# Attention of a four-layer kernel: another opening, a copy of the first keys, and low-part key products on 64 rows

## The chip, the core and the metric

The kernel runs on one core of a Trainium2 chip. A core has TensorE (matrix products, in PE rows; its weight loads in PEld rows), VectorE (DVE), ScalarE (ACT), GpSimd (POOL) and SyncE (SP, which here issues the DMAs). The metric is the device time of one execution in microseconds.

## The reference, cut to what matters

The whole program is four layers of feed-forward, attention, feed-forward, on a residual x of 1024 rows and 256 columns. The change lies in stage l2f, which runs twice and begins with a grouped-query attention, and in the attention of l0a, which shares its inner loop. For l2f the reference is:

```
h = rms(x, ln_w)                        # here behind a layer norm of the residual
q, k = rope(h @ wq, h @ wk)             # 32 query heads, 8 key heads of 64
scores = einsum('bqhd,bkhd->bhqk', q, repeat(k, 4)) / sqrt(64)
scores = where(causal, scores, -1e30)
o = einsum('bhqk,bkhd->bqhd', softmax(scores), repeat(h @ wv, 4))
x = x + o @ wo
```

The kernel rounds the operands of these products to a shorter form (fp32r) and keeps what is lost as a second, low part.

## The kernel before, in words

Each stage is a block: every engine has its own list of instructions, joined by semaphores, and a block ends when all engines have ended. `l2f` is the block `layernorm`, then the block `l2_attention`, then the feed-forward.

`layernorm` (kind "both") normalises twice in one, writes the rows, lets TensorE transpose them (L240) and ScalarE and VectorE write xnT (L276, L266); GpSimd writes a second, singly normalised copy to `acc` (L229, eight instructions).

`l2_attention` has an opening and a loop. In the opening TensorE projects eight tiles of values (L1616; each 2 x 2 instructions of 512 columns) into the score banks, then six units of queries and keys (`project`, L1434: first keys of half 0 and 1, then two pairs of heads with two halves each), one after the other through one PSUM bank `share`. A unit is rotated: ScalarE copies it (`copy_raw`, L1460), SP swaps its halves by four DMAs of 32 rows (`swap_halves`, L1467), VectorE multiplies the unit and its swapped copy by the tables (L1443, L1444), GpSimd adds (`add`, L1471). When all six are whole, ScalarE rounds six pieces (`round_piece`, L1481 for keys, L1484 for queries), and the low parts are subtracted: query pieces on GpSimd (L1500, two halves each), the second key half on GpSimd, the first on VectorE (`split_first_keys`, L1494). Values are rounded on GpSimd (L1320) and split on VectorE (L1325).

The loop goes over 8 key groups; a group has 32 units: 8 query tiles of 128 rows in the order 4, 3, 5, 2, 6, 1, 7, 0, by 4 heads. In step s TensorE makes the scores of unit s+8, transposes the probabilities of unit s+4 (L1124), multiplies those of the tile of s with the values (L1144), and has one job for the next or the last group (`PROJECT`, `OUTPUT`). For scores, `q` holds per head 64 rows of the high part and 64 rows of the low part, for odd heads the other way round; the keys stand twice, in both halves of the rows. So the product with `k[0]` (L1108) gives both query parts times the high keys in 128 rows, and the product with `k[1]` (L1112) adds both times the low keys. A tile above 3 has two blocks of up to 512 keys, in two banks. Between the two products of the last block a bf16 product adds the causal mask (L1111). VectorE takes the maximum (L1221), ScalarE the exponential (L1174), VectorE the inverse of the sum (L1233), GpSimd scales the probabilities (L1207); after the transpose ScalarE rounds (L1190) and VectorE subtracts (L1248).

The next group's pieces are rounded and split in steps 20 to 26 (`ROUND_AT`, `SPLIT_AT`). Keys of half 1 and late queries go as soon as tile 7 is scored (28 units); keys of half 0 and early queries must wait until tile 0, the last, is scored (32 units), as they overwrite what it reads. `before_scores` makes the next group's first unit wait for the low part of the keys.

`l0a` runs the same loop with 4 groups; its pieces come from tiles that DMAs have loaded (L1683 rounds, L1691 splits).

Of the kernel before, what the change touches and what calls it, by code (L numbers as in the profile page):

```python
# [21 lines left out]
P = 128  # L22
# [977 lines left out]
class GroupAttention:  # L1000
# [25 lines left out]
    def __init__(self, s, nc, ident, dv, mask, hooks):  # L1026
# [3 lines left out]
        self.k = [s.sb(f"k_part{m}", [P, T], F32R) for m in range(2)]  # L1030
        self.v = s.sb("v_parts", [P, NT, P], F32R)
# [62 lines left out]
    def pe(self, pe, groups):  # L1094
        nc = self.nc

        def scores(g, n, last):
# [6 lines left out]
            queries = self.q[:, head, qt * P:(qt + 1) * P]  # L1104
            for b in range(qt // 4 + 1):
                out = self.psS[:, n % 2, b, :]
                w = min(max((qt + 1) * P - b * HALF, 2 * P), HALF)
                nc.tensor.matmul(out[:, 0:w], queries, self.k[0][:, b * HALF:b * HALF + w], start=True, stop=False)  # L1108
                if b == qt // 4:
                    diagonal = out[:, qt % 4 * P:(qt % 4 + 1) * P]  # L1110
                    nc.tensor.matmul(diagonal, self.ident16[:], self.mask16[:], start=False, stop=False)  # L1111
                done = nc.tensor.matmul(out[:, 0:w], queries, self.k[1][:, b * HALF:b * HALF + w],  # L1112
                                        start=False, stop=True)
# [140 lines left out]
class Hooks:  # L1254


    def before_scores(self, pe, g, n):
        pass
# [17 lines left out]
class Splits(Hooks):  # L1276
# [9 lines left out]
    PIECES = ((None, 1), (0, 1), (1, 1), (None, 0), (0, 0), (1, 0))  # L1286
    ROUND_AT = {20: 0, 21: 1, 22: 2, 23: 3, 24: 4, 25: 5}
    SPLIT_AT = {21: 0, 22: 1, 23: 2, 25: 4, 26: 5}
# [6 lines left out]
    def before_scores(self, pe, g, n):  # L1295
        to, n = g + n // 32, n % 32
        if n == 0:
            pe.wait_ge(self.k_split, to + 1)
        if n in (0, 2, 4, 6):
            pe.wait_ge(self.split, 5 * to + 2 + n // 2)  # L1300
# [7 lines left out]
    def split_order(self, i):  # L1308

        return i + 1 if i < 3 else i  # L1310

    def pool_split(self, pool, to, i, before):

        pool.wait_ge(self.rounded, 6 * to + i + 1)
        before()
        self.split_piece(pool, to, i).then_inc(self.split, 1)
        pool.wait_ge(self.split, 5 * to + self.split_order(i))
# [12 lines left out]
    def split_first_keys(self, dve, to):  # L1330
        dve.wait_ge(self.rounded, 6 * to + 4)
        self.split_piece(dve, to, 3).then_inc(self.k_split, 1)


    def act_start(self, act):
        self.whole_ready(act, 0)
        for i in range(6):
            self.round_piece(0, i).then_inc(self.rounded, 1)

    def pool_start(self, pool):  # L1340
        self.round_values(0, slice(1, NT))
        self.round_values(0, slice(0, 1))
        for i in (0, 1, 2, 4, 5):
# [7 lines left out]
    def act_step(self, act, g, s, last):  # L1351
        if last or s not in self.ROUND_AT:
            return
        i = self.ROUND_AT[s]
        if i == 0:
            self.whole_ready(act, g + 1)

        act.wait_ge(self.att.scored, 32 * g + (28 if i < 3 else 32))
        self.round_piece(g + 1, i).then_inc(self.rounded, 1)
# [13 lines left out]
    def dve_step(self, dve, g, s, last):  # L1373
        if last:
            return
        if s == 23:
# [7 lines left out]
class L2Hooks(Splits):  # L1384
# [15 lines left out]
    def __init__(self, core, s):  # L1400
# [4 lines left out]
        self.wo = s.sb("w_o_group", [P, KD, D])  # L1405
        self.oT = s.sb("oT", [P, KD, P])
# [21 lines left out]
    def project(self, u):  # L1428

        which, half = u // 2, u % 2  # L1430
        at, step = (KD * D, P) if which == 0 else ((which - 1) * P, D)
        for k in range(KD):
            w = at + k * step
            done = self.nc.tensor.matmul(self.share[:], self.wp[:, w:w + P], self.hT[:, k, half * HALF:(half + 1) * HALF],  # L1434
# [1225 lines left out]
```

## Time and profile before

| | |
|---|---|
| time, median of 3 runs | 4105.12 us (4104.71 to 4109.14) |
| profiled execution | 4106.84 us, span 4104.7 us |
| TensorE busy | 3435.9 us (84%), 18336 instructions |
| TensorE weight loads | 2695.2 us (66%) |
| VectorE busy | 2468.9 us (60%) |
| ScalarE busy | 1958.3 us (48%) |
| GpSimd busy | 1650.0 us (40%) |
| mean granted clock of TensorE | 0.916 |

The shares are averages over the whole span; each stage has its own bound. l2f's attention stands at about 1030 to 1818 us and again at 2676 to 3463 us, l0a's at about 80 to 412 us. In a timeline row the columns are start, duration, engine, line, operation, what is written and read, shapes and count; in brackets stands the idle time of the engine before it and what ended it. Ends of products are modelled, so their starts are the better guide.

### The profile page before, as it was taken

The numbers are of one execution on the slowest core, as the hardware profiler recorded it, in microseconds if no ns is written. First come the engines' busy times: TensorE is split into PE (matmuls) and PEld (weight loads), VectorE is DVE, ScalarE is ACT, GpSimd is POOL, SyncE is SP. The second block draws the span as 40 slices with busy tenths as digits, with TensorE's granted clock in tenths as the row PEclk, the third lists the DMA queues.
The fourth block names the chain that finished last, engine by engine and source line by source line (L and its number), as shares of the span: only waits on it lengthen the run. The fifth ranks groups of instructions, "written<-read, shape, count | busy, mean of one in ns | idle before, by whom it ended". The sixth has DMA issues, their size and how long they took to land. (4 is left out here: it accounts for less than half of the span.)

```text
span 4104.7 us, 59374 instructions
## 1 busy us (share of the span) xinstructions
PE 3435.9 (84%) x18336; PEld 2695.2 (66%) x18336; DVE 2468.9 (60%) x4855; ACT 1958.3 (48%) x3906; POOL 1650.0 (40%) x1266
## 2 busy tenths in 40 slices
PE   5788697589588888879986888868888887998979
PEld 4566585278366666658865777636666665887868
DVE  3777554944477777775456333337777777445554
ACT  3777434333366666663332222136666666334333
POOL 1665121911466666631203333146666663221211
PEclk8999898999899999999997777779999999999989
DMA  2000231432111100003310000011110000432222
GB/s 80 17 25 2 82 108 57 138 104 77 47 27 26 28 22 22 18 23 128 111 38 5 0 0 0 10 44 28 26 29 22 22 18 19 133 107 79 98 79 78
DMA packets 81040, 202.84 MB, mean 49 GB/s; under 512 B 16923, under 2 KB 20123, under 8 KB 80662
## 3 DMA queue, kind: packets, MB, share of 16 engines
q1 hardware_dynamic: 80774, 201.26, 15.7%
q8 instruction: 63, 1.03, 0.1%
q14 instruction: 59, 0.48, 0.0%
q10 hardware_dynamic: 144, 0.07, 0.0%
HBM read 171.39 MB, written 4.69 MB: 43 GB/s over the span
## 5 line engine op out<-in xcount | busy, mean ns | idle before, releaser
L1207 POOL TENSOR_TENSOR probs<-probs,row_inverse 128x640 f32<-128x640 f32 (+7 forms) x640 | 732.9, 1146 | 640.2 <-DVE row_inverse L1233 625.8
L548 PE MATMUL psUp<-xnT_part,weights_part 128*128 128x512 f32 x3456 | 839.9, 392 | 3.3 <-POOL weights_part L522 1.3
L548 PEld LDWEIGHTS psUp<-xnT_part,weights_part 128*128 128x128 f32 x3456 | 634.2, 189 | 125.5 <-issue 3.2
L525 POOL TENSOR_TENSOR weights_part<-weights,weights_part 128x768 fp32r<-128x768 f32 x136 | 251.1, 1850 | 1025.3 <-ACT weights_part L598 1025.3
L1190 ACT ACTIVATE probsT_part<-psT 128x512 fp32r<-128x512 f32 (+1 forms) x960 | 440.3, 489 | 315.1 <-PE psT L1124 313.6
L1221 DVE TENSOR_REDUCE neg_max<-psS 128x1 f32<-128x640 f32 (+7 forms) x640 | 477.7, 746 | 177.7 <-PE psS L1112 177.5
L1108 PE MATMUL psS<-k_part,q_parts 128*128 128x512 f32 (+1 forms) x960 | 421.8, 439 | 180.8 <-DVE k_part L1494 84.5
L1248 DVE TENSOR_TENSOR probsT_part<-psT,probsT_part 128x512 fp32r<-128x512 f32 (+1 forms) x960 | 505.6, 552 | 107.8 <-ACT probsT_part L1190 91.6
L1124 PE MATMUL psT<-ident,probs 128*128 128x128 f32 x2880 | 455.2, 281 | 88.7 <-DVE probsT_part L1248 83.4
L1174 ACT ACTIVATE probs<-psS,neg_max 128x640 f32<-128x640 f32 (+7 forms) x640 | 474.3, 741 | 75.4 <-DVE neg_max L1221 70.2
L559 PEld LDWEIGHTS psDown<-weights_part,hidden_part 128*128 128x128 f32 x3456 | 460.2, 195 | 56.1 <-issue 23.3
L559 PE MATMUL psDown<-weights_part,hidden_part 128*128 128x256 f32 x3456 | 470.4, 287 | 31.2 <-DVE hidden_part L709 31.2
L1144 PE MATMUL psO<-probsT_part,v_parts 128*128 128x512 f32 x1440 | 451.6, 430 | 6.0 <-DVE probsT_part L1248 6.0
L1124 PEld LDWEIGHTS psT<-ident,probs 128*128 128x128 f32 x2880 | 331.1, 142 | 166.5 <-DVE probsT_part L1248 125.3
L694 DVE TENSOR_TENSOR prod<-psUp,silu 128x512 f32<-128x512 f32 x272 | 188.1, 691 | 368.2 <-ACT silu L609 368.2
L616 ACT ACTIVATE hidden_part<-hidden 128x512 fp32r<-128x512 f32 x296 | 187.1, 632 | 452.1 <-DVE hidden L704 422.8
L1112 PE MATMUL psS<-k_part,q_parts 128*128 128x512 f32 (+1 forms) x960 | 402.3, 419 | 0.0
L1108 PEld LDWEIGHTS psS<-k_part,q_parts 128*128 128x128 f32 x960 | 191.1, 199 | 258.7 <-issue 158.7
L709 DVE TENSOR_TENSOR hidden_part<-hidden,hidden_part 128x512 fp32r<-128x512 f32 x296 | 205.2, 693 | 209.2 <-ACT hidden_part L616 209.2
L609 ACT ACTIVATE silu<-psUp 128x512 f32<-128x512 f32 x272 | 162.3, 597 | 292.9 <-PE psUp L548 292.8
L1144 PEld LDWEIGHTS psO<-probsT_part,v_parts 128*128 128x128 f32 x1440 | 249.6, 197 | 40.8 <-issue 12.1
L1112 PEld LDWEIGHTS psS<-k_part,q_parts 128*128 128x128 f32 x960 | 200.4, 209 | 18.9 <-issue 10.0
(297 smaller groups left out, 4870.6 us busy)
## 6 DMA issues: line engine op xcount, KB each, us to landing
gates<-gate_rows SPq DMA_DIRECT2D x136, 512.0 KB, 4.0
weights<-in_l_ffn SPq DMA_DIRECT2D x148, 384.0 KB, 4.3
qk_swapped<-qk_raw SPq DMA_DIRECT2D x384, 64.0 KB, 2.0
bc_broadcast<-bc_rows SPq DMA_DIRECT2D x32, 512.0 KB, 4.7
w_group<-in_l_wgroup SPq DMA_DIRECT2D x16, 384.0 KB, 3.2
q_whole<-q_steps SPq DMA_DIRECT2D x32, 128.0 KB
w_o_group<-in_l_wo SPq DMA_DIRECT2D x16, 256.0 KB, 2.7
rope<-in_l_rope SPq DMA_DIRECT2D x2, 1024.0 KB, 6.5
```

The source lines that it names most:

```text
L525: nc.gpsimd.tensor_tensor(w[1][:, j, :], wt[:, j, :], w[0][:, j, :].bitcast(F32), ALU.subtract).then_inc(w_split, 1)
L548: last = nc.tensor.matmul(psU[:, u % 2, g, :], wp[:, j, g * D + k * P:g * D + (k + 1) * P], xp[:, k, cols(half)], start=n == 0, stop=n == ...
L559: last = nc.tensor.matmul(psD[:, t // 2, (t % 2) * D:(t % 2 + 1) * D], hp[:, u % 2, q * P:(q + 1) * P], wp[:, j, 2 * D:3 * D], start=openi ...
L1108: nc.tensor.matmul(out[:, 0:w], queries, self.k[0][:, b * HALF:b * HALF + w], start=True, stop=False)
L1112: done = nc.tensor.matmul(out[:, 0:w], queries, self.k[1][:, b * HALF:b * HALF + w], start=False, stop=True)
L1124: done = nc.tensor.transpose(self.psT[:, c % 2, (b % 4) * P:(b % 4 + 1) * P], self.p[:, n % 4, b * P:(b + 1) * P], self.ident[:])
L1144: last = nc.tensor.matmul(self.psO[:], self.v[:, b, :], self.pT[m][:, self.place(quad) + b, :, :].rearrange("p h w -> p (h w)"), start=i = ...
L1174: nc.scalar.activation(self.p[:, n % 4, 0:w], scores[:, 0:w], ACT.Exp, bias=self.negmax[:, at:at + 1], accum_out=self.rowsum[:, at:at + 1] ...
L1190: nc.scalar.activation(out, in_, ACT.Copy).then_inc(self.first[c % 2], 1)
L1207: self.nc.gpsimd.tensor_tensor(self.p[:, n % 4, 0:w], self.p[:, n % 4, 0:w], self.rinv[:, at:at + 1].to_broadcast([P, w]), ALU.mult).then_ ...
L1221: nc.vector.tensor_reduce(self.negmax[:, at:at + 1], scores[:, 0:self.blocks(n) * P], AX.X, ALU.max, negate=True).then_inc(self.maxed, 1)
L1248: nc.vector.tensor_tensor(out, in_, first.bitcast(F32), ALU.subtract).then_inc(self.emptied[c % 2], 1)
```

## The change

In `l2_attention` the norm moves into the block; queries and keys are projected first, each unit into a bank of its own; three value tiles follow, and the other five are projected in the six steps ahead of the loop. Pieces are rounded and split as soon as their unit is whole. The keys are rounded as pieces 0 and 1; a new piece, `FIRST_KEYS`, copies the first 256 keys into tiles of their own (`k0`), which tile 0 reads, and both key halves are rounded once 28 units are scored. For tiles above 3 the low keys are multiplied by the high part of the queries alone, in 64 rows: block 0 on rows 0 to 63, block 1 on rows 64 to 127. The high queries stand on one half of the rows, so SP copies the late half of the queries to the other half by four DMAs of 64 rows per group (`repeat_queries`), and the first scores of a group wait for them. The low query part times the low keys is no longer computed for these tiles. In `l0a` the keys are handled the same way; its low products stay as they are.

```diff
             queries = self.q[:, head, qt * P:(qt + 1) * P]
+            keys = self.k0 if qt == 0 else self.k
+            both = self.hooks.both_halves(head, qt) if qt >= 4 else None
             for b in range(qt // 4 + 1):
...
-                nc.tensor.matmul(out[:, 0:w], queries, self.k[0][:, b * HALF:b * HALF + w], start=True, stop=False)
+                nc.tensor.matmul(out[:, 0:w], queries, keys[0][:, b * HALF:b * HALF + w], start=True, stop=False)
...
-                done = nc.tensor.matmul(out[:, 0:w], queries, self.k[1][:, b * HALF:b * HALF + w],
-                                        start=False, stop=True)
+                if both is None:
+                    done = nc.tensor.matmul(out[:, 0:w], queries, keys[1][:, b * HALF:b * HALF + w],
+                                            start=False, stop=True)
+            if both is not None:
+                for b in range(2):
+                    w = min(max((qt + 1) * P - b * HALF, 2 * P), HALF)
+                    done = nc.tensor.matmul(self.psS[:, n % 2, b, 0:w], both[b],
+                                            keys[1][64 * b:64 * b + 64, b * HALF:b * HALF + w], start=False, stop=True)
             done.then_inc(self.scored, 1)
...
-    PIECES = ((None, 1), (0, 1), (1, 1), (None, 0), (0, 0), (1, 0))
-    ROUND_AT = {20: 0, 21: 1, 22: 2, 23: 3, 24: 4, 25: 5}
-    SPLIT_AT = {21: 0, 22: 1, 23: 2, 25: 4, 26: 5}
+    PIECES = ((None, 1), (None, 0), (0, 1), (1, 1), (0, 0), (1, 0))
+    FIRST_KEYS = len(PIECES)
+    ROUND_AT = {20: (0, 1), 21: (2,), 22: (3,), 24: (4,), 25: (5,), 26: (FIRST_KEYS,)}
+    SPLIT_AT = {21: 0, 22: 2, 23: 3, 25: 4, 26: 5, 27: FIRST_KEYS}
...
-        if s == 23:
+        if s == 21:
             self.split_first_keys(dve, g + 1)
...
+    def both_halves(self, head, qt):
+
+        cols = slice(qt * P, (qt + 1) * P)
+        late = slice(qt * P - HALF, (qt + 1) * P - HALF)
+        own = slice(64 * (head % 2), 64 * (head % 2) + 64)
+        other = slice(64 - own.start, 128 - own.start)
+        halves = [self.att.q[own, head, cols], self.again[other, head // 2, late]]
+        return halves[::-1] if head % 2 else halves
+
+    def repeat_queries(self, sp, to):
+        sp.wait_ge(self.rounded, 7 * to + 4)
+        for head in range(4):
+            own = slice(64 * (head % 2), 64 * (head % 2) + 64)
+            other = slice(64 - own.start, 128 - own.start)
+            sp.dma_start(self.again[other, head // 2, :].bitcast(F32),
+                         self.att.q[own, head, HALF:T].bitcast(F32)).then_inc(self.again_loaded, 16)
+
+    def before_scores(self, pe, g, n):
+        super().before_scores(pe, g, n)
+        if n % 32 == 0:
+            pe.wait_ge(self.again_loaded, 64 * (g + n // 32) + 64)
...
     def pe_step(self, pe, g, s, last):
+        if -6 <= s < -1:
+            self.project_values(pe, s + 9)
+        if s == -1:
+            pe.wait_ge(self.v_sb, NT)
...
+    unit_banks = [psS[:, u // 2, u % 2, :] for u in range(4)] + list(hooks.late_banks)
...
         @block.gpsimd
         def _(pool):
-            for u in range(hooks.UNITS):
+            norm.pool(pool)
+            for u in range(3):
                 hooks.add(pool, 0, u)
-            pool.wait_ge(v_sb, NT)
-            hooks.pool_start(pool)
+            hooks.pool_split(pool, 0, 0, lambda: None)
+            hooks.add(pool, 0, 3)
+            hooks.pool_split(pool, 0, 2, lambda: pool.wait_ge(hooks.whole_done, 4))
+            for u in (4, 5):
+                hooks.add(pool, 0, u)
+            for i in (3, 4, 5, hooks.FIRST_KEYS):
+                hooks.pool_split(pool, 0, i, lambda: pool.wait_ge(hooks.whole_done, 6))
             att.pool(pool, G)
...
             pe.wait_ge(hooks.wp_loaded, 16)
             for u in range(hooks.UNITS):
-                if u:
-                    pe.wait_ge(hooks.share_read, u)
-                hooks.project(u)
-            pe.wait_ge(v_sb, NT)
+                if u == 0:
+                    pe.wait_ge(even_ready, NH)
+                    pe.wait_ge(odd_ready, NH)
+                hooks.project(u, unit_banks[u])
+            pe.wait_ge(wv_loaded, 16)
+            for t in range(3):
+                hooks.project_values(pe, t)
...
+            for u in range(4):
+                raw(u)
+            round_piece(0)
+            raw(4)
+            round_piece(1)
+            raw(5)
+            round_piece(2)
+            for t in range(3):
+                hooks.copy_values(act, t)
+                round_piece(3 + t)
+            round_piece(hooks.FIRST_KEYS)
             att.act(act, G)
...
             if stage == "l2f":
-                layernorm(core, "both", "l2_ln_w")
                 l2_attention(core)
```

## Rows read from the trace of the kernel before

**Rows 1.** Windows: us, busy us of each engine (instructions), clock, DMA share, GB/s.
```profile
1097.00:1819.00 722.00, 623.38 (x3176) 452.31 (x3176) 538.42 (x1194) 468.21 (x1074) 438.39 (x381) 0.95 0.09 21
```

**Rows 2.** Waits of TensorE, 1097 to 1819: total us, times, longest.
```profile
PE psS L1108 <- DVE k_part L1494: 42.3, 8, 12.3
PE psT L1124 <- DVE probsT_part L1248: 32.4, 68, 1.2
PE psS L1108 <- ACT probs L1174: 20.5, 27, 1.2
```

**Rows 3.** Timeline, the second opening (last row: first opening): start, us, engine, line.
```profile
2676.29 0.33 SPq L157 DMA_DIRECT2D wcol<-in_l_ln_w  x1
...
2684.25 0.75 DVE L266 TENSOR_SCALAR xnT<-psT,wcol 128x512 f32<-128x512 f32 x1 [0.95 <-PE psT L240]
...
2694.11 16.32 PE L1616 MATMUL psS<-w_v,xnT 128*128 128x512 f32 x32 [9.90 <-DMA w_v<-in_l_wv]
...
2697.93 0.60 ACT L1632 ACTIVATE v_all<-psS 128x512 f32<-128x512 f32 x1 [12.99 <-PE psS L1616]
...
2733.91 0.69 DVE L1444 SCALAR_TENSOR_TENSOR rotated<-qk_swapped,rope 128x512 f32<-128x512 f32 x1 [2.46 <-DMA qk_swapped<-qk_raw]
...
2738.31 11.02 POOL L1500 TENSOR_TENSOR q_parts<-qk_whole,q_parts 64x512 fp32r<-64x512 f32 x8
...
2749.41 3.67 POOL L1207 TENSOR_TENSOR probs<-probs,row_inverse 128x640 f32<-128x640 f32 x3
...
1067.89 2.49 SPq L1467 DMA_DIRECT2D qk_swapped<-qk_raw  x4
```

**Rows 4.** Page, part 6, DMA issues: KB each, us to landing.
```profile
qk_swapped<-qk_raw SPq DMA_DIRECT2D x384, 64.0 KB, 2.0
```

**Rows 5.** Timeline, a boundary between two key groups of l2f.
```profile
1263.75 0.62 ACT L1481 ACTIVATE k_part<-qk_whole 128x512 fp32r<-128x512 f32 x1
...
1268.49 1.26 ACT L1484 ACTIVATE q_parts<-qk_whole 64x512 fp32r<-64x512 f32 x2
...
1268.91 1.25 PE L1124 MATMUL psT<-ident,probs 128*128 128x128 f32 x8 [0.53 <-DVE probsT_part L1248]
...
1269.09 2.60 POOL L1500 TENSOR_TENSOR q_parts<-qk_whole,q_parts 64x512 fp32r<-64x512 f32 x2
...
1274.44 0.79 PE L1108 MATMUL psS<-k_part,q_parts 128*128 128x512 f32 x1 [4.28 <-DVE k_part L1494]
```

**Rows 6.** Timeline, a boundary of l0a.
```profile
180.70 0.79 PE L1108 MATMUL psS<-k_part,q_parts 128*128 128x512 f32 x1 [5.19 <-DVE k_part L1691]
```

**Rows 7.** Timeline of TensorE, one unit of tile 4, full clock.
```profile
1304.03 0.39 PE L1108 MATMUL psS<-k_part,q_parts 128*128 128x512 f32 x1
1304.26 0.40 PE L1112 MATMUL psS<-k_part,q_parts 128*128 128x512 f32 x1
...
1304.86 0.60 PE L1124 MATMUL psT<-ident,probs 128*128 128x128 f32 x4
```

**Rows 8.** Timeline, 32-row and 128-row products of l2a beside each other.
```profile
2271.46 0.19 PEld L2278 LDWEIGHTS ps<-B_level,X 128*128 128x128 f32 x1
2271.77 1.41 PEld L2287 LDWEIGHTS ps<-state,staged_T 32*128 32x128 f32 x12
...
2291.31 2.82 PE L2295 MATMUL ps<-R,Y 128*128 128x64 f32 x12 [1.45 <-DVE R L2396]
...
2295.32 0.69 PE L2306 MATMUL ps<-u,AT 128*128 128x64 f32 x2
2295.94 0.69 PE L2304 MATMUL ps<-state,staged_T 32*128 32x64 f32 x2
```

**Rows 9.** Windows around rows 8; the column before the DMA share is the clock.
```profile
2271.00:2272.00 1.00, 1.00 (x10) 0.88 (x9) 0.80 (x2) 0.00 (x0) 0.00 (x0) 1.00 0.00 0
2287.00:2303.00 16.00, 13.93 (x57) 12.14 (x58) 1.66 (x3) 1.16 (x3) 0.00 (x0) 0.50 0.00 0
```

## What the change is predicted to do

> **What bounds the kernel now.** I read the page's engine shares first, then the two stretches of the grouped-query attention of stage l2f, its waits, single units, and last its opening and its group boundaries. In the first of these stretches (722 us, and the second is as long) TensorE is busy 623 us, VectorE 538, ScalarE 468 and GpSimd 438 [rows 1]. TensorE's waits there show what else ends last: 42.3 us on the low part of the keys (12.3 at the opening and seven times 4.28 at the boundaries between key groups), 32.4 us on the emptying of transposed probabilities, 20.5 us on exponentials [rows 2]. So TensorE is the bound of the steady state, and a microsecond put on or taken off it there counts nearly whole. I count nine tenths, because the waits other than those on keys are 53 of 722 us and a slower TensorE eats some of them. At the boundaries and openings it is a chain through other engines.
>
> The profiled execution took 4106.8 us (span 4104.7 and 2.1 around it), 1.7 above the median of the runs, 4105.1. The sum is made against 4106.8, and 1.7 is taken off at the end.
>
> **Part 1, the opening (twice).** Now: the layer norm begins at 2676.29, its transposed rows are ready at 2685.0, but the first product starts at 2694.11, as the old stage ends only when GpSimd has written its copy of the rows. Eight value tiles take 16.3 us, then six query/key units share one PSUM bank, then everything is rounded and split, and GpSimd scales its first probabilities at 2749.41, 73.1 us after the start [rows 3]. This first scaling sets the pace of what follows, so I time it in the new order.
> The first query/key projection starts at 2685.2. TensorE comes out of idle time, so I give it the 3.6 us of the first value tile (2694.11 to its copy at 2697.93, less 0.2). Its raw copy starts at 2688.8 and takes 0.6: 2689.4. Four swap DMAs follow at 0.63 us each (4 in 2.49, the last one's own 0.59 off) [rows 3]; the last lands 2.0 after its issue [rows 4]: 2693.4. The swapped product (0.7) and the add (1.3, as half a query piece) give the first whole unit at 2695.5. The five others follow at about 2.8, the issue of four DMAs (2.5) and a handover; with the two pieces that GpSimd splits in between that is 2709.9 for the last. Then GpSimd splits three query pieces at 2.76 (eight halves took 11.02) and the small key copy (some 0.7 by its columns): 2718.9. That is 42.6 after the start against 73.1, a gain of 30.5 [rows 3].
> What is late next: five value tiles now stand in the steps around it, 2.0 us each (16.3/8), and their rounding. That costs between nothing and 10 us; I take 5, since TensorE waits for GpSimd in part of these steps. Gain 26 each, 52 in all. Bounds: 16 each (nothing of the 10 hidden, and the units up to 0.7 slower each) and 31. The norm's work on GpSimd ends before its first add, so it costs nothing; without that cover it would be the 9.1 us (2685.0 to 2694.1) that it costs now.
>
> **Part 2, the key copy at the boundaries of l2f (14 times).** Now TensorE's last transposes end at 1270.15, and the next group's scores start at 1274.44, 4.28 idle, because the first half of the keys can be rounded only when the old group's last tile has been scored [rows 5]. With the copy both halves are rounded three steps earlier, and that wait goes. Two others are late next.
> First, GpSimd's first query piece: it ends at 1271.7 [rows 5], and 0.6 later in the new order because ScalarE rounds one key half (0.62) more ahead of it: 1272.3. That alone would leave 2.1 of the 4.28 as a gain.
> Second, the wait that the change adds: the first scores of every group wait for the four DMAs that repeat the late queries on the other rows. They are issued only when ScalarE has rounded the fourth piece. That ends now at 1269.75, and 0.62 later in the new order: 1270.4 [rows 5]. Four issues follow on SP, whose queue is empty by then: the last starts 3 x 0.63 = 1.9 later, at 1272.3. A swap of half the size lands 2.0 after its issue [rows 4]. I take 2.3 for 128 KB: 1274.6, and 0.1 to the semaphore. So the scores start at 1274.7, 0.25 later than now. Queued behind this wait on TensorE is its whole next step (transposes, values), for which ScalarE and VectorE wait in turn. 14 x 0.25 = +3. Bounds: -2.1 each (the copy lands in time) to +0.8 (two issues' time more), that is -30 to +11. The rounding, the subtraction on VectorE and the split on GpSimd are the same work moved; the added 256 columns (0.4 on ScalarE, 0.65 on GpSimd) come after the boundary, where these engines wait: nothing, or 0.4 x 14 = 6 without that cover.
>
> **Part 3, the key copy in l0a (3 boundaries).** No queries are repeated there. TensorE idles 5.19 us until 180.70 [rows 6]. As in l2f a query piece on GpSimd is late next, and it leaves about half of the idle time as a gain, less what VectorE's key split, moved ahead of a reciprocal that this piece waits for, delays it: I take 2 each, -6 in all, between 0 and -15. The opening of l0a keeps its length within 1 us.
>
> **Part 4, low parts as two 64-row products.** It touches tiles 4 to 7: 4 tiles x 4 heads x 8 groups x 2 stages = 256 units. A unit of tile 4 takes 0.83 us on TensorE now, from its first product at 1304.03 to the next transpose at 1304.86 [rows 7]: 512 columns take 0.23, twice, and the rest holds two products of 256 columns and the mask. The new order is: 0.23 and 0.12 for the high parts, 0.06 for the mask (128 columns at the same rate), a change from 128 to 64 rows, the pair, a change back.
> No row shows 64-row products. The nearest are 32-row products between 128-row ones [rows 8], at either level of the clock [rows 9]. At the full clock the weight loads of one kind follow each other at 0.11 (12 in 1.41, the last one's 0.19 off). From the last 128-row load (2271.46) to the first 32-row load (2271.77) it is 0.31. So the first load after a change isn't fetched ahead, and comes 0.20 late. At the half clock, runs of one kind go at 0.218 per instruction (12 in 2.82), and alternating pairs start every 0.62 (2295.32, 2295.94), that is 0.62 - 2 x 0.218 = 0.18 per change, twelve pairs in a row. So a change costs 0.18 to 0.20, of which 0.11 is the weight load that is no longer hidden.
> The Trainium skill ("TensorEngine Tiling (Array Packing)", Key Properties) says that changing the tiling mode drains the engine, while a change of tile within the mode does not. These rows bear it out for 32 rows.
> The pair: the first product streams 512 columns in 0.21. The second needs its own weights (0.11) and then streams beside it: 0.11 + w/2.4 GHz, so 0.22 for 256 columns, 0.27 for 384, 0.32 for 512. Tile 4: 0.23 + 0.12 + 0.06 + 0.20 + 0.22 + 0.20 = 1.03 against 0.83. In the old unit some loads behind the short mask were exposed too, so I take 0.01 off: +0.19. Tile 5 is the same. Tile 6 (384) has 0.94 now and 1.13 then, tile 7 (512) 1.04 and 1.23: the longer overlap saves just what the later start of the second product takes. 256 x 0.19 = 49, nine tenths of it 44. Bounds: without any price of the changes the unit loses only the second product, 0.12, so -28. If the two products don't run beside each other, 0.11 more per unit, 0.30 x 256 = +77 with nothing hidden.
> The same skill ("TensorE: Matmul & The Clock Gate", Part 3) lets products on separate row groups start some 4 ns apart; by that tiles 6 and 7 would lose 0.05 and 0.10 less, 9 us in all, and the sum would be 4085. No row here shows it.
>
> **Sum.** 4106.8 - 52 + 3 - 6 + 44 = 4095.8, less 1.7: **4094 us**. By itself this case can lie between 4065 and 4122.
>
> **Rivals.**
> A. Changing to 64 rows costs nothing, as the weights are fetched ahead. Against it stand the changes of [rows 8]; for it, that none of them is a 64-row one. Part 4 becomes -28: 4094 - 44 - 28 = 4022.
> B. The repeated queries land in time, and the boundary waits on GpSimd alone. For it: ScalarE's order may shift by less than 0.6, and issues may be shorter. Against it: they must land 2.3 sooner. 4094 - 33 = 4061.
> C. The other side: the second 64-row product of a pair doesn't run beside the first, so the change pays two changes of mode and saves no columns. Its place is each wide unit's end, its price 0.30. 4094 - 44 + 77 = 4127, slower by 22. Slower (by over 8) begins where a wide unit costs 0.27 more: (52 + 6 - 3 + 8) / (256 x 0.9). For it: no run shows two products side by side. Against it: the two use separate rows and separate banks.
>
> **How the numbers follow.** Forecast 0.55, A 0.18, B 0.12, C 0.15. A measurement tells 0.2% (8 us) from no change. With the opening uncertain by some 10, the boundaries by 10 and the switch by 10, the forecast gives faster 0.31, same 0.16, slower 0.08; A 0.18 faster; B 0.11 faster, 0.01 same; C 0.03 same, 0.12 slower. Together faster 0.60, same 0.20, slower 0.20. The range 4012 to 4127 leaves out the lower third of A and the upper half of C.
>
> **What would show it.** Part 1: first scaling some 43 us after the norm's start. Part 2: TensorE's wait at the seven boundaries still about 4.3 us, now ended by the DMA of the repeated queries; under 2.5 and ended by GpSimd speaks for B. Part 3: 3 us instead of 5.19. Part 4: from the mask to the first 64-row load a gap of some 0.2, the second product some 0.11 behind the first, the unit of tile 4 at 1.02; 0.7 speaks for A, 1.13 for C. I am wrong if the attention's steady groups (722/8 = 90 us now) get clearly shorter, or the openings gain under 16 us.

## The result and the profile of the changed kernel

The changed kernel takes 4098.15 us (median of 20 runs, 4092.46 to 4104.41), the kernel before in the same runs 4107.67: ratio 0.9976, 95% interval 0.9969 to 0.9983. The forecast was 4094. The profiled execution of the changed kernel, 4104.41 us with a span of 4102.4, is the slowest of its 20, so the two spans differ by 2.3 us only where the medians differ by 9.5; lengths of single stages carry a few us of that.

The windows view of the first attention of l2f in the changed kernel (answering to [rows 1], the same columns; its stretch holds five of the value tiles more):

```profile
1056.00:1813.00 757.00, 656.48 (x3198) 446.47 (x3196) 539.67 (x1197) 475.74 (x1091) 448.13 (x393) 0.94 0.10 26
```

TensorE's waits in the same stretch, total us, times, longest (answering to [rows 2]):

```profile
PE psT L1133 <- DVE probsT_part L1257: 34.7, 62, 1.6
PE psS L1111 <- DMA late_queries_again<-q_parts: 29.4, 8, 3.9
PE psS L1111 <- ACT probs L1183: 18.6, 27, 1.4
...
PE psT L1133 <- POOL probs L1216: 3.0, 4, 0.9
```

The wait for VectorE's key part is gone, and a DMA wait of nearly its length stands in its place; the longest wait for VectorE's emptying has grown from 1.2 to 1.6, and there are waits for GpSimd's scalings.

The timeline of the changed kernel in the second opening: start, us, engine, line (answering to [rows 3]):

```profile
2673.52 0.33 SPq L157 DMA_DIRECT2D wcol<-in_l_ln_w  x1
...
2682.34 7.11 PE L1484 MATMUL psS<-xnT,w_group 128*128 128x512 f32 x16 [0.94 <-DVE xnT L1764]
2684.34 0.60 ACT L1511 ACTIVATE qk_raw<-psS 128x512 f32<-128x512 f32 x1 [2.20 <-PE psS L1484]
2684.96 16.19 SPq L1518 DMA_DIRECT2D qk_swapped<-qk_raw  x24
...
2707.17 0.59 PE L1111 MATMUL psS<-k_part,q_parts 128*128 128x512 f32 x2 [2.07 <-DMA late_queries_again<-q_parts]
...
2715.45 2.46 POOL L1216 TENSOR_TENSOR probs<-probs,row_inverse 128x640 f32<-128x640 f32 x2
```

The first product starts 8.8 us after the norm's start, which was 17.8, and GpSimd's first scaling 41.9 after it, which was 73.1. The first score product has waited 2.07 for the repeated queries.

Timeline of a boundary between two key groups of l2f (answering to [rows 5]); the last row is a boundary of l0a (to [rows 6]):

```profile
1238.84 1.26 ACT L1547 ACTIVATE q_parts<-qk_whole 64x512 fp32r<-64x512 f32 x2
1239.25 1.25 PE L1133 MATMUL psT<-ident,probs 128*128 128x128 f32 x8 [0.52 <-DVE probsT_part L1257]
...
1240.12 2.43 SPq L1461 DMA_DIRECT2D late_queries_again<-q_parts  x4
...
1244.40 0.63 PE L1111 MATMUL psS<-k_part,q_parts 128*128 128x512 f32 x2 [3.90 <-DMA late_queries_again<-q_parts]
...
180.35 0.49 PE L1111 MATMUL psS<-k_part,q_parts 128*128 128x512 f32 x1 [1.01 <-POOL q_parts L1818]
```

ScalarE has rounded the fourth piece at 1240.10, SP issues four DMAs until 1242.55, and the last lands so that the scores start at 1244.40: 3.90 idle instead of 4.28. In l0a 1.01 is left of 5.19.

Timeline of TensorE alone, full clock, a unit of tile 4 (answering to [rows 7]) and one of tile 7:

```profile
1365.82 0.51 PE L1111 MATMUL psS<-k_part,q_parts 128*128 128x512 f32 x2
1366.17 0.23 PE L1114 MATMUL psS<-mask_bf,ident_bf 128*128 128x128 bf16 x1
1366.34 0.50 PE L1121 MATMUL psS<-k_part,late_queries_again 64*128 64x512 f32 x1
1366.34 0.38 PE L1121 MATMUL psS<-k_part,q_parts 64*128 64x256 f32 x1
1366.76 0.66 PE L1133 MATMUL psT<-ident,probs 128*128 128x128 f32 x4
...
1608.39 0.62 PE L1111 MATMUL psS<-k_part,q_parts 128*128 128x512 f32 x2
1608.85 0.23 PE L1114 MATMUL psS<-mask_bf,ident_bf 128*128 128x128 bf16 x1
1609.01 0.49 PE L1121 MATMUL psS<-k_part,late_queries_again 64*128 64x512 f32 x1
1609.02 0.49 PE L1121 MATMUL psS<-k_part,q_parts 64*128 64x512 f32 x1
1609.44 0.44 PE L1133 MATMUL psT<-ident,probs 128*128 128x128 f32 x2
```

Both products of a pair start together (3 ns apart in the records), 0.16 after the mask's start, and the next product follows 0.42 later. The unit of tile 4 takes 0.94 (0.83 before), that of tile 7 1.05 (1.04 before). First quartiles over one stage (unit by unit, from the first product to the next product that isn't a score) say the same: 0.826 to 0.935 in tiles 4 and 5, 0.936 to 1.001 in tile 6, 1.042 to 1.054 in tile 7.

Yet a steady group, from its first scores to the next group's, has become 3.6 us longer: a mean of 90.79 us before and 94.38 after (twelve groups each, the first and last of a stage left out). Sixteen units lose 4 x (0.11 + 0.11 + 0.065 + 0.012) = 1.2 us of that by their own length, and the boundary gains 0.4. The experiments look for the rest.

### The profile page after: what moved, and what is told of

Its sections match the earlier page's. It is cut to its first block and busy times, and to the rows that moved or that the text cites. A ratio compares the mean times of both kernels' runs of the same rounds, so it can differ in the third digit from the quotient of the medians.

```text
span 4102.4 us, 59597 instructions
## 1 busy us (share of the span) xinstructions
PE 3487.8 (85%) x18336; PEld 2677.8 (65%) x18336; DVE 2462.9 (60%) x4855; ACT 1962.9 (48%) x3926; POOL 1666.3 (41%) x1286
## 3 DMA queue, kind: packets, MB, share of 16 engines
q8 instruction: 64, 1.05, 0.1%
## 5 line engine op out<-in xcount | busy, mean ns | idle before, releaser
L1133 PE MATMUL psT<-ident,probs 128*128 128x128 f32 x2880 | 469.4, 286 | 101.6 <-DVE probsT_part L1257 90.4
L1133 PEld LDWEIGHTS psT<-ident,probs 128*128 128x128 f32 x2880 | 322.7, 142 | 230.6 <-DVE probsT_part L1257 143.4
L1111 PE MATMUL psS<-k_part,q_parts 128*128 128x512 f32 (+2 forms) x880 | 358.7, 456 | 126.1 <-DMA late_queries_again<-q_parts 58.9
L1111 PEld LDWEIGHTS psS<-k_part,q_parts 128*128 128x128 f32 x880 | 175.1, 203 | 206.3 <-issue 135.2
L704 DVE TENSOR_TENSOR hidden<-prod,gates 128x512 f32<-128x512 f32 x272 | 198.9, 731 | 16.5 <-DVE prod L694 4.7
L1610 PE MATMUL share<-w_o_group,oT 128*128 128x256 f32 x512 | 154.8, 430 | 18.5 <-DVE oT L1575 18.3
```

The lines of the kernel that those rows point to most:

```text
L1111: nc.tensor.matmul(out[:, 0:w], queries, keys[0][:, b * HALF:b * HALF + w], start=True, stop=False)
L1133: done = nc.tensor.transpose(self.psT[:, c % 2, (b % 4) * P:(b % 4 + 1) * P], self.p[:, n % 4, b * P:(b + 1) * P], self.ident[:])
```

## The experiments

Medians in us; the kernel before, run beside each of them, took between 4106.2 and 4107.9. An interval is 3 to 7 us to either side.

| run | what is in it | us | ratio to before, 95% |
|---|---|---|---|
| after | all | 4098.2 | 0.9969 to 0.9983 |
| e9 | opening alone | 4057.2 | 0.9860 to 0.9893 |
| e2 | opening, key copy | 4027.3 | 0.9790 to 0.9817 |
| e5 | e2, first keys split later | 4008.2 | 0.9732 to 0.9768 |
| e12 | e5, boundary filled | 4000.1 | 0.9730 to 0.9759 |
| e6 | e2, DMAs, no wait | 4025.3 | 0.9781 to 0.9811 |
| e1 | e2, DMAs and wait | 4058.8 | 0.9873 to 0.9903 |
| e10 | pairs in tile 7 alone | 4023.1 | 0.9781 to 0.9813 |
| e8 | pairs in tiles 5 to 7 | 4051.7 | 0.9852 to 0.9882 |
| e3 | after, half of each pair | 4097.0 | 0.9970 to 0.9988 |
| e11 | after, first keys split later | 4068.7 | 0.9886 to 0.9919 |
| e4 | e1 without 256 products | 4062.4 | 0.9875 to 0.9905 |
| e7 | e2 without 256 products | 4006.0 | 0.9734 to 0.9764 |

**Do the two products of a pair overlap?** e3 leaves the second one out (the mask product then ends the sum of its bank):

```diff
-                for b in range(2):
+                for b in range(1):
```

> The changed kernel with the second 64-row product of each pair left out (the low part of one half of the rows is not computed for keys 512 and up). Theory 1 (the two products of a pair run beside each other on separate rows, started 3 ns apart as the trace of the changed kernel has it, so the second costs nothing): within 8 us of 4098. Rival (the starts are shown together, but the second product streams after the first, or its weight load is exposed): 0.11 to 0.21 less per unit, 256 units, nine tenths of it: 25 to 48 us faster, 4050 to 4073.

4097.0, and mean group length 94.31 against 94.38. The second product costs nothing that these runs can tell: rival C of the prediction falls, by the starts and by the time.

**What do pairs, wait and DMAs cost?** In e1 and e2 the wide tiles use full-row products; e2 also drops the repeated queries; e6 issues their DMAs and waits for none.

The first two lines of this diff are the edit of all three, the next two go in e2 and e6, the last (with its two like) in e2:

```diff
-            both = self.hooks.both_halves(head, qt) if qt >= 4 else None
+            both = None
...
-        if n % 32 == 0:
-            pe.wait_ge(self.again_loaded, 64 * (g + n // 32) + 64)
...
-            hooks.repeat_queries(sp, 0)
```

> The changed kernel, but the low-part products of wide tiles take all 128 rows again, one product per block of 512 keys; the repeated queries are still copied by DMA and still waited for. Theory 1 (the 64-row products themselves are the price: two changes of tiling mode in each of 16 wide units of a group, and through them a lower granted clock, 3.85 us a group as between the two traces): 16 groups x 3.85 = 61 us faster than the changed kernel, 4098 - 61 = 4037 us; group period 90.5 us against 94.35; time at the half clock about 7.8 us per group (before) and not 10.7 (after). Rival (the price is what came with the products, the DMAs and TensorE's wait for them): within 8 us of 4098, period 94.

> As e1_full_rows_wait, and the copy of the repeated queries and the wait for it are left out too: the opening and the key copy alone. Theory 1: the boundary then waits for GpSimd's first query piece, about 2.2 us against 3.9, 14 x 1.7 = 24 us, and the two openings lose the 2.1 us that the first scores wait for these DMAs: 4037 - 24 - 4 = 4009 us. Rival (another wait takes the DMA's place at the boundary at the same length, as GpSimd's piece is late or the half clock after the idle time costs the same): 4033 us, boundary wait still over 3.3 us.

> As e2_full_rows, with the DMAs of the repeated queries issued as in the changed kernel, but nothing waits for them or reads them. Theory 1 (the 31 us between e1 and e2 are TensorE's wait at the boundaries and openings): as e2, 4027 within 8. Rival (the transfers themselves disturb the queue's other loads or the engines' access to memory): 4040 or more.

The pairs cost 4098.2 - 4058.8 = 39 us, not 61: the 3.85 us a group that I put on them is partly something else, the split of the copied keys, as e5 and e11 show below. A group of e1 takes 92.35 us, where 90.5 was expected. The wait costs 4058.8 - 4027.3 = 31 (28 expected): in e2 TensorE idles 1.86 to 2.17 at a boundary, ended by GpSimd, where about 2.2 was expected. The transfers alone cost nothing that shows (4025.3 against 4027.3).

**By tile.** e8 keeps full rows in tile 4 and moves the wait to the ninth unit; e10, likewise, has pairs in tile 7 alone (`qt >= 7`, `n % 32 == 24`):

```diff
-            both = self.hooks.both_halves(head, qt) if qt >= 4 else None
+            both = self.hooks.both_halves(head, qt) if qt >= 5 else None
...
-        if n % 32 == 0:
+        if n % 32 == 8:
```

> The changed kernel with tile 4, the first of a group, in full-row products; tiles 5 to 7 keep their 64-row pairs, and the wait for the repeated queries moves from the group's first scores to those of its ninth unit. Theory 1 (wait 31 us, pairs 39 us, of which the full-clock units put 0.115 on tiles 4 and 5, 0.065 on 6, 0.012 on 7): the wait goes whole, and 0.63 of the pairs' price stays: 4027 + 25 = 4052 us. Rival (TensorE's wait only moves to the ninth unit, or the pairs' price goes by the count of changes of mode, three quarters of it): 4057 to 4083.

> The changed kernel with 64-row pairs in tile 7 alone (4 units of a group, 64 in all); the other wide tiles use full-row products, and the repeated queries are waited for at tile 7's first unit. Theory 1 (a pair's price is two changes of mode less the columns that it saves, at the full clock 0.012 us in tile 7 against 0.115 in tile 4): 64 x 0.012, 1 us, so as e2 within 8: 4028. Rival (each pair costs the 0.15 us that e1 and the changed kernel differ by, whatever its columns, as it costs clock and not only time): 4037.

e8 gives 4051.7, near the 4052 of the prices by tile; its boundary wait is GpSimd's 1.9 again, so the wait is gone. But a price by the count of changes had 4057, and the interval (4047 to 4059) holds both. e10 gives 4023.1 (4018 to 4031) and excludes the 4037 of a price that is the same for every pair: tile 7's pairs cost nothing that shows, and by its unit (1.042 to 1.054) two changes of mode and the saved columns nearly balance there. By the lengths of the units no tile gains.

**The opening by itself.** e9 is e2 with the pieces of the kernel before (of some seventy lines taken out or put in, the core):

```diff
-            keys = self.k0 if qt == 0 else self.k
+            keys = self.k
...
-    PIECES = ((None, 1), (None, 0), (0, 1), (1, 1), (0, 0), (1, 0))
+    PIECES = ((None, 1), (0, 1), (1, 1), (None, 0), (0, 0), (1, 0))
```

> The new opening alone: the keys are held as in the kernel before (no key copy, old order of the pieces at the boundaries), low products on 128 rows, no repeated queries. Theory 1 (the openings give 26 each as both traces show, and the key copy the rest of the 80 us between the kernel before and e2): 4107 - 53 = 4054 us, so the key copy is worth 27 in e2. Rival (the openings' gain is partly given back in the steps that follow, and the key copy gives more): 4070 or more.

4057.2: the openings are worth 51 us, 25 each. Its group length, 90.72, is that of the kernel before.

**What the key copy gives back.** In e2 a boundary is 2.4 us shorter than before, but a mean group (89.59) only 1.2. The timeline of e2 behind its boundary at 1413.04 (first row), rows of GpSimd, TensorE's transposes and VectorE:

```profile
1413.04 0.49 PE L1111 MATMUL psS<-k_part,q_parts 128*128 128x512 f32 x1 [1.88 <-POOL q_parts L1561]
...
1424.31 1.25 POOL L1216 TENSOR_TENSOR probs<-probs,row_inverse 128x640 f32<-128x640 f32 x1 [0.16 <-POOL q_parts L1561]
...
1425.70 0.72 POOL L1554 TENSOR_TENSOR first_keys_part<-qk_whole,first_keys_part 128x256 fp32r<-128x256 f32 x1
...
1426.59 1.25 POOL L1216 TENSOR_TENSOR probs<-probs,row_inverse 128x640 f32<-128x640 f32 x1 [0.16 <-POOL first_keys_part L1554]
...
1427.97 0.76 PE L1133 MATMUL psT<-ident,probs 128*128 128x128 f32 x5 [0.94 <-POOL probs L1216]
...
1428.51 1.53 DVE L1342 TENSOR_TENSOR v_parts<-v_all,v_parts 128x448 fp32r<-128x448 f32 x1 [0.61 <-POOL v_parts L1337]
...
1431.36 0.77 PE L1133 MATMUL psT<-ident,probs 128*128 128x128 f32 x5 [1.57 <-DVE probsT_part L1257]
```

GpSimd works here without a gap, its scaling waits for the split of the copied keys, TensorE for the scaling (0.94); VectorE's value split, 1.53, which itself has waited 0.61 for GpSimd, then falls ahead of the emptying that TensorE needs (1.57). In the kernel before, TensorE's two waits in this place were 0.71 each, both for VectorE. e5 and e11 move the split three steps on, shortly ahead of a pause of GpSimd (2.0 us in e2):

```diff
-    SPLIT_AT = {21: 0, 22: 2, 23: 3, 25: 4, 26: 5, 27: FIRST_KEYS}
+    SPLIT_AT = {21: 0, 22: 2, 23: 3, 25: 4, 26: 5, 30: FIRST_KEYS}
```

> The opening and the key copy alone (as e2_full_rows), with GpSimd's split of the copied first keys moved from step 27 to step 30 of the group. Theory 1 (what the key copy gives at the boundary is given back 15 to 20 us later, since GpSimd works without a pause from the boundary on and its scalings are late by the 0.73 us split and its 0.16 handover: in e2 TensorE waits 0.94 for a scaling and 1.57 for VectorE there, where the kernel before waits 0.71 and 0.71): these waits fall by about 0.9 a boundary, 17 boundaries, 15 us, so 4027 - 15 = 4012 us. Rival (the query pieces ahead of it make the scalings late anyway, or the later split delays the scalings of step 31): within 8 us of 4027.

> The changed kernel with GpSimd's split of the copied first keys moved from step 27 to step 30, the edit that took 19 us from e2. Theory 1 (here TensorE's DMA wait gives GpSimd 2 us more at the boundary, and its trace shows the late scaling, 0.93, and VectorE's 1.56 behind it in one group of three only): a third of what e5 gained, 6 us, 4092. Rival (the late split costs the changed kernel as much as e2): 19 us less, 4079.

e5 takes 19 us off e2 (15 expected), and 4008.2 is 2.5% under the kernel before. TensorE's waits in six groups of e5 (total us, times, longest):

```profile
PE psT L1133 <- DVE probsT_part L1257: 23.5, 48, 0.7
...
PE psS L1111 <- POOL q_parts L1561: 11.2, 6, 1.9
...
PE psT L1133 <- POOL probs L1216: 1.1, 5, 0.3
```

The long ones are back at 0.7 and 0.3. In the changed kernel the same edit takes off 29 us, where I expected 6 and the rival 19. I had misread its trace: only the 0.93 for the scaling is confined to one group in three, the long wait for VectorE (1.27 to 1.56) is in each of the three. But the waits of six groups fall by 5.6 us only (26.0 to 23.1 on VectorE, 2.7 to nothing on GpSimd), and the six groups by 14.8 (566.1 to 551.4). The rest is in TensorE's busy time, 494.01 to 484.84 for the same 2400 products. Windows around that place in one group of the changed kernel (columns as in [rows 1]):

```profile
1258.00:1265.00 7.00, 4.51 (x27) 2.82 (x25) 6.00 (x15) 4.06 (x12) 5.65 (x7) 1.00 0.00 0
1265.30:1271.90 6.60, 6.05 (x18) 4.33 (x18) 3.81 (x10) 2.46 (x7) 1.49 (x3) 0.50 0.16 40
```

The same place in e11:

```profile
1250.50:1257.50 7.00, 5.80 (x34) 3.85 (x31) 6.52 (x18) 5.19 (x14) 5.97 (x7) 1.00 0.00 0
1257.60:1264.20 6.60, 6.01 (x30) 4.32 (x31) 5.42 (x12) 3.17 (x8) 3.18 (x4) 1.00 0.13 40
```

In this group of the changed kernel TensorE stands through its two waits (busy 4.51 of 7 us), and behind them the granted clock is the lower level, 1.2 GHz: 18 products and transposes in 6.6 us. In this group of e11, where the two waits are 0.71 and 0.32, it stays at 2.4 GHz: 30 of them. By the trace's clock records a steady group spends 7.5 us at the half clock (1.2 GHz) before, 11.0 in the changed kernel, 7.8 in e11.

That is no rule from group to group. In e2 the same two waits (0.94 and 1.57) stand in each of the twelve groups, and in six of them the clock stays at 2.4 GHz behind them, as in the group of e2 shown above:

```profile
1425.00:1432.00 7.00, 4.17 (x26) 2.67 (x24) 5.50 (x13) 3.62 (x10) 5.65 (x7) 1.00 0.00 0
1432.30:1438.90 6.60, 5.93 (x31) 4.69 (x32) 5.47 (x12) 3.33 (x8) 2.65 (x4) 1.00 0.14 40
```

In e11, as in the changed kernel, eight of twelve groups have some half clock in this place (mean over all twelve 2.3 us, and 3.4 in the changed kernel). So the 29 us of the edit are measured, and a group of e11 spends 3.3 us less at the half clock; that the two waits bring the lower clock is argued and not shown.

**Are saved columns worth their time?** e4 (from e1) and e7 (from e2) leave out the low product of keys 512 and up in the wide tiles:

```diff
+            short = qt >= 4 and self.dv == 64
...
-                if both is None:
+                if not (short and b == 1):
```

> As e1_full_rows_wait, with the low-part product of the second key block left out in the wide tiles (keys 512 and up get no low part): what a pair would save if a product on 128 rows could hold both, with no change of tiling mode. The columns left out take 0.11 us in tiles 4 and 5, 0.16 in tile 6 and 0.21 in tile 7, mean 0.15, 256 units, nine tenths of it: 34 us under e1, so 4003 if e1 is 4037. The difference from the changed kernel, which streams the same columns in the same time, is then the price of the mode changes alone: Theory 1 says 95 us, 0.37 per unit, of which the trace shows 0.11 ahead of the pair and 0.21 behind it. Rival (the mode change is cheap and the clock or a wait sets the period): less than 50 us between this and the changed kernel.

> As e2_full_rows, with the low-part product of the second key block left out in wide tiles (keys 512 and up get no low part), 256 products of 0.11 to 0.21 us. In e4 leaving them out gained nothing: waits on ScalarE and GpSimd and time at the half clock took the 2.4 us of each group. Theory 1 (the columns that a wide unit saves are given back whatever the boundary waits for, since the shorter unit only reaches those waits earlier): 4027 within 8 us. Rival (e4 gained nothing because the boundary with its DMA wait held the group's length; TensorE is the bound elsewhere): 34 us less, 3993.

e4 saved nothing (4062.4 against e1's 4058.8), e7 21 us of the 34. e4 is 36 us under the changed kernel: under the 50 of its rival, far from the 95 that would have put the whole price on the changes of mode. Windows view of five steady groups of e1, and two of TensorE's waits in them:

```profile
1236.50:1697.25 460.75, 396.09 (x2001) 286.16 (x2001) 339.62 (x755) 297.98 (x685) 286.09 (x251) 0.94 0.12 29
```

```profile
PE psS L1111 <- ACT probs L1183: 12.8, 15, 1.2
PE psT L1133 <- POOL probs L1216: 5.5, 10, 0.9
```

The same two views of e4:

```profile
1239.00:1699.68 460.68, 388.89 (x1921) 279.18 (x1921) 339.01 (x755) 296.31 (x685) 286.19 (x251) 0.93 0.12 29
```

```profile
PE psS L1112 <- ACT probs L1184: 16.2, 15, 1.5
PE psT L1134 <- POOL probs L1217: 8.1, 10, 0.9
```

Eighty products of 0.11 to 0.21 us less (12 us) make TensorE 7.2 less busy; the missing 5 go with the lower clock (10.2 us of each of these groups at the half clock in e1, 13.6 in e4), and the 7.2 go into longer waits for ScalarE and GpSimd and some smaller ones. That both kernels settle at 92.15 us a group to within a tenth I can't derive from their work, nor from the sum of the half clock: in l2f's second run e1's groups have that length with 6.8 us of it. What holds that length stays open. Neither theory on e7 was right: part of the columns' time comes back, part doesn't.

**Is the clock a cost of its own?** e12 lets TensorE work in the boundary's idle time:

```diff
     def before_scores(self, pe, g, n):
+        if n == 32:
+            pe.wait_ge(self.share_read, self.jobs_before(g, 24, False))
+            for _ in range(24):
+                self.nc.tensor.matmul(self.share[:, 0:P], self.att.ident16[:], self.att.mask16[:], start=True, stop=True)
         super().before_scores(pe, g, n)
```

> As e5_split_later, and TensorE fills part of its 1.87 us of idle time at each boundary of l2f with 24 products of the 16-bit identity and mask (128 columns each, into the shared bank that has been read), whose results nothing uses. Theory 1 (part of a group's length is time at the half clock that follows TensorE's idle stretches: a group of e5 spends 4.6 us of it, most of it just behind the boundary, and each costs about half its length): the stretch behind the boundary goes, 1.5 to 2 us a group, 14 boundaries, 21 to 28 us: 3980 to 3987. Rival (the half clock there doesn't depend on this idle time, or its products run while the engine would have waited anyway): 4008 within 8 us; if the 24 products last longer than the wait, up to 10 us more.

4000.1, the lowest median of all, 8 us under e5's; but the two intervals overlap, so that only the 21 to 28 us of Theory 1 are excluded, not that the products gain nothing. The half clock behind the boundary is gone, but in part of the groups a stretch 19 us on and one 56 us on remain, so the mean falls from 4.6 to 3.1 us a group only. The expectation had most of e5's 4.6 behind the boundary; the trace has 1.7 there, in six of the twelve groups, and half of that is 0.8 us a group, 12 in all. Windows view of three groups of e12:

```profile
1318.47:1404.53 86.06, 77.40 (x424) 56.35 (x425) 67.47 (x153) 59.60 (x139) 57.20 (x50) 1.00 0.10 26
1230.83:1318.47 87.64, 79.02 (x424) 57.48 (x425) 67.50 (x153) 59.54 (x139) 57.19 (x50) 0.98 0.10 25
1404.53:1493.75 89.22, 80.63 (x424) 58.81 (x425) 67.67 (x153) 59.52 (x139) 57.16 (x50) 0.96 0.09 25
```

The same 424 products take 77.40, 79.02 and 80.63 us at mean clocks of 1.00, 0.98 and 0.96, and the group is longer by just that. The third has (1 - 0.96) x 2 x 89.2 = 7 us at the half clock and costs 3.2 more than the first, so each costs nearly half its length. The Trainium skill ("TensorE: Matmul & The Clock Gate", HAM oscillation) prices throttled time at half of itself too; these rows agree.

## Why the prediction came out near, step by step

That the sum came so near (4094 against 4098.2) is in part luck: its terms miss to both sides, by 14, 19, 5 and 2 us. As a ladder from the kernel before, each step a difference of two runs:

| step | predicted | measured |
|---|---|---|
| openings | -52 | -51 (e9) |
| key copy without its later costs, l2f and l0a | -29 - 6 = -35 | -49 (e5 less e9) |
| split of the copied keys on GpSimd | 0 | +19 (e2 less e5) |
| wait for the repeated queries | +33 | +31 (e1 less e2) |
| 64-row pairs | +44 | +39 (after less e1) |

The second and fourth rows of the prediction are its part 2 taken apart: 2.1 gained down to GpSimd's limit, 2.35 lost to the DMA, 14 times. Of the 14 us that the second row gives beyond its forecast, boundaries that are 2.41 shorter instead of 2.1 make 4, l0a some 3; the other 7 or so are within the error of the two runs. The ladder depends on its order: without the misplaced split (e11 less e5) wait and pairs cost 60 and not 71, and in the changed kernel the split costs 29.

**Part 1** held in the chain (first scaling 44.1 and 41.9 us after the norm's start, 42.6 predicted) and in its time.

**Part 2** named the right successor and nearly its length (3.90, where 4.28 + 0.25 = 4.53 was predicted; the fourth piece was to be rounded 0.62 later, but its rounding ends 0.40 ahead of the end of TensorE's transposes in both kernels). Its step that failed is the sentence that the added columns on GpSimd "come after the boundary, where these engines wait: nothing". GpSimd doesn't wait there: from 5.3 us behind the boundary on (in e2 from the boundary itself) it works for over 12 us with no gap but handovers of 0.16, and 0.73 us in that place cost 19 to 29 us in all. The kernel before shows this already. Windows (columns as in [rows 1], GpSimd's busy time the fifth) from 5.7 us behind its boundary on, and from 5.3 us on in the changed kernel:

```profile
1280.10:1291.80 11.70, 10.16 (x56) 7.48 (x56) 8.06 (x20) 7.98 (x21) 10.94 (x10) 1.00 0.00 0
1249.67:1262.44 12.77, 11.35 (x60) 7.82 (x58) 8.53 (x20) 9.16 (x24) 11.71 (x11) 1.00 0.00 0
```

My price without cover, 6, counted ScalarE's work and took no account of what a late engine makes later.

**Part 3** was too small: -6, where the norm behind l0a starts 9.9 us sooner (419.2 against 429.1; 2.2 sooner in e9, without a key copy, so some 8 to 10 are the copy's). Half of the stall was to remain; 1.01 of 5.19 did. Two of the groups became 4.3 and 4.0 shorter (75.6 and 75.3 to 71.3); the first kept its 72.2, as it now spends 13.7 us at the half clock and 4.0 before.

**Part 4** has its total nearly right for reasons that are partly wrong. The change to 64 rows costs 0.16 from the mask's start to the pair, less 0.06 for the mask's columns: 0.10, not 0.20. The change back is as forecast: 0.42 from the pair to the next product, 0.21 of it columns. The second product starts with the first, not 0.11 behind. So the unit at the full clock loses 0.11, 0.11, 0.065 and 0.012, mean 0.075, instead of 0.19, and 256 of these are 19 us, not 49. The other 20 of the 39 are what the prediction priced at nothing: time at the half clock, and waits. From e1 to the changed kernel the half clock grows from 9.0 to 11.0 us a group, by one profiled execution of each, about 1 us of length for each of 16 groups. That leaves some 4, which I can't place.

The Trainium skill ("TensorE: Matmul & The Clock Gate", Part 3) has row-group products start about 4 ns apart; the trace agrees with 3. The sum by it, 4085, lies further from the measured time although its start is the right one, as the other terms miss too. The Trainium skill also says that a change of mode drains the engine ("TensorEngine Tiling (Array Packing)", Key Properties). The trace agrees in that a change costs time on both sides, 0.10 and 0.21. Loads of weights behind a full-row unit of the kernel before and behind a pair, the same two units of tile 4 as above:

```profile
1304.76 0.46 PEld L1124 LDWEIGHTS psT<-ident,probs 128*128 128x128 f32 x4
...
1366.76 0.42 PEld L1133 LDWEIGHTS psT<-ident,probs 128*128 128x128 f32 x4 [0.24 <-issue]
```

The first starts 0.10 ahead of its transpose (1304.86, [rows 7]), the second with it (1366.76): behind a pair the weights aren't fetched ahead. Whether that is all or the engine drains besides, no run here separates.

Rival A falls with e1: without the pairs it is 39 us faster, not slower. Rival B falls with the trace (DMA, 3.90); e2 shows the wait that it had named, for GpSimd, 1.9 where 4.28 - 2.1 = 2.2 had been left. Rival C falls with e3.

## What to carry to other kernels

Count a saved column as saved only where the engine doesn't merely reach its next wait sooner: here leaving out 256 products gained nothing in one place and 21 us in another. A copy that shortens a stall has to be paid by some engine, and the place of that payment matters more than its size: 0.73 us a group on a GpSimd that works without a gap cost 19 to 29 us, and three steps later TensorE's waits there are as before. If a transfer is waited for at a group's start, do the first units the old way and wait at the first unit that needs it (e8); and here the best was to leave the pairs out altogether.

## What the runs showed of the hardware that I had not expected

- Two 64-row products on separate rows and banks run beside each other: leaving out the second, of 256 to 512 columns, gains nothing that shows (e3, 4097.0 against 4098.2), and both start within 4 ns.
- A stall of TensorE can cost more than its length: in one group of the changed kernel, behind 2.5 us of waits (0.93 and 1.56), the clock was granted at 1.2 GHz for the next 6.6 us, in which 18 products and transposes ran instead of 30. Behind the same waits it stayed at 2.4 GHz in six of e2's twelve groups.
- Products whose results nothing uses, put in an idle stretch of 1.9 us, remove the half clock behind it (1.7 us a group), while the rest of a group keeps its 3 us (e5 3.0, e12 3.1).
- Sixty-four DMAs of 128 KB beside the attention cost nothing measurable when nothing waits for them (e6, 4025.3 against e2's 4027.3), and 31 us when TensorE waits for them (e1, 4058.8).
